# Running minima over whole rows in the segment stages of a four-layer graph network

**Profile.** One profiled execution on the slowest core, in us unless ns is written; L12 is line 12 of the kernel. 1 busy time (PEld: TensorE's weight loads), 2 busy tenths in 40 slices (PEclk: granted clock), 3 DMA queues, 4 the chain that ended last, 5 costly groups with the idle time before them and its releaser, 6 DMA issues.

```text
span 5768.8 us, 73843 instructions
## 1 busy us (share of the span) xinstructions
PE 3449.5 (60%) x22778; PEld 2134.0 (37%) x22779; DVE 4039.7 (70%) x6650; ACT 1882.1 (33%) x2462; POOL 3893.4 (67%) x2525
## 2 busy tenths in 40 slices
PE   1322222222215647776333677699888997888888
PEld 1322222222212212223332222244444444788888
DVE  5799889888949959998994899935220013556665
ACT  0000000000004439997441899910010113233334
POOL 0488888888888878998887899800446512667664
PEclk6555555555557769998555899999999998999999
DMA  9522222222239933434993344376646663434443
GB/s 409 182 1 1 1 1 1 1 1 1 1 71 353 344 99 103 108 90 143 325 325 93 109 107 107 87 260 247 226 158 239 227 234 121 119 117 129 129 118 96
DMA packets 507290, 790.27 MB, mean 137 GB/s; under 512 B 294190, under 2 KB 389789, under 8 KB 469401
## 3 DMA queue, kind: packets, MB, share of 16 engines
q1 hardware_dynamic: 336886, 750.71, 39.1%
q0 software_dynamic: 164128, 35.36, 8.6%
q10 hardware_dynamic: 6146, 2.68, 0.2%
HBM read 603.67 MB, written 165.59 MB: 133 GB/s over the span
## 4 chain that ended last, share of the span: by engine, by line
PE 30%; DVE 18%; POOL 16%; issue 16%; DMA 8%; another core or an unknown queue 6%; ACT 3%; SPq 1%; DVEq 0%; POOLq 0%; ACTq 0%
POOL edge_weight_and_count L722 16%; PE PS L793 15%; DVE tiles L1838 7%; PE PS L1182 6%; DVE feature_major L1778 5%; PE PS L1166 5%; DMA tiles<-edge_weight_and_count 5%; DVE tiles L1831 4%; PE PS L1161 2%; DMA copies_then_records<-edge_count 2%; PE PS L970 1%; ACT feature_major L1533 1%; DMA tiles<-edge_count 1%; PE PS L1031 1%
## 5 line engine op out<-in xcount | busy, mean ns | idle before, releaser
L743 POOL DMA_INDIRECT sorted_edges<-record_slot,place_slot x784 | 1630.2, 2079 | 277.0 <-issue 234.7
L722 POOL DMA_INDIRECT edge_weight_and_count<-weight_and_count,target x784 | 1234.7, 1575 | 448.0 <-issue 245.3
L781 POOL DMA_INDIRECT feature_major<-message_table,copies_then_records x480 | 575.1, 1198 | 492.9 <-DMA message_table<-node_major 210.2
L793 PE MATMUL PS<-tiles,node_major 128*128 128x448 f32 (+1 forms) x2100 | 837.4, 555 | 53.9 <-DMA tiles<-edge_weight_turned 21.1
L837 PE MATMUL PS<-consts,key_slot 128*128 128x128 f32 x798 | 198.5, 427 | 1011.2 <-DVE target L1641 575.5
L793 PE MATMUL PS<-tiles 128*64 128x392 f32 (+1 forms) x3200 | 630.6, 515 | 282.7 <-DVE tiles L1838 280.1
L1838 DVE SCALAR_TENSOR_TENSOR tiles<-tiles,copies_then_records 128x1568 f32<-128x1568 f32 (+1 forms) x400 | 698.5, 1780 | 35.5 <-issue 17.8
L762 POOL DMA_INDIRECT paired_edges<-copies_then_records,edges x328 | 325.7, 993 | 558.5 <-issue 438.2
L1778 DVE SCALAR_TENSOR_TENSOR feature_major<-tiles,s,feature_major 128x1600 f32<-128x1600 f32 (+3 forms) x384 | 679.4, 1843 | 18.1 <-ACT tiles L1348 17.5
L793 PEld LDWEIGHTS PS<-tiles,node_major 128*128 128x128 f32 (+1 forms) x2100 | 403.8, 196 | 447.6 <-issue 397.1
L837 PEld LDWEIGHTS PS<-consts,key_slot 128*128 128x128 f32 x798 | 154.2, 222 | 1034.4 <-DVE target L1641 588.7
(11 more groups left out here) (376 smaller groups left out, 4954.6 us busy)
## 6 DMA issues: line engine op xcount, KB each, us to landing
tiles<-edge_weight_turned SPq DMA_DIRECT2D x72, 1568.0 KB
tiles<-edge_count SPq DMA_DIRECT2D x72, 1568.0 KB
tiles<-edge_weight_and_count SPq DMA_DIRECT2D x48, 1600.0 KB
edge_weight_and_count<-feature_major SPq DMA_DIRECT2D x48, 1568.0 KB, 39.4
copies_then_records<-edge_count SPq DMA_DIRECT2D x192, 392.0 KB
tiles<-edge_weight_and_count SPq DMA_DIRECT2D x48, 1536.0 KB
feature_major<-types_and_sources SPq DMA_DIRECT2D x119, 512.0 KB
edge_weight_turned<-feature_major SPq DMA_DIRECT2D x48, 768.0 KB
```

Of the source, the lines that this page charges most:

```text
L722: nc.gpsimd.indirect_dma_start(out=edge_d, out_offset=bass.IndirectOffsetOnAxis(ap=idx[:, s, a:a + 1], axis=0), in_=pay[:, s, a, :], in_of ...
L743: nc.gpsimd.indirect_dma_start(out=rec_d, out_offset=bass.IndirectOffsetOnAxis(ap=place_slot[:, s, a:a + 1], axis=0), in_=rec_slot[:, s, a ...
L781: nc.gpsimd.indirect_dma_start(out=msg[i % GATHERED][:, a, :], out_offset=None, in_=table_d, in_offset=bass.IndirectOffsetOnAxis(ap=rec[:, ...
L793: return nc.tensor.matmul(out_ap, lhsT, rhs, start=start, stop=stop)
```

**Old kernel.**

| | us |
|---|---|
| median of 3 runs | 5752.65 |
| lowest and highest run | 5752.01, 5765.35 |
| profiled execution, its own time | 5770.54 |
| profiled execution, span | 5768.8 |
| VectorE busy | 4039.7 (70% of the span) |
| GpSimd busy | 3893.4 (67%) |
| TensorE busy | 3449.5 (60%) |
| ScalarE busy | 1882.1 (33%) |

**Reference program.**

```python
def gat_layer(x, W, a_s, a_d, b, src, dst):
    h = (x @ W).reshape(-1, H, C)                      # H = 4 heads, C = 32
    al_src = jnp.einsum('nhc,hc->nh', h, a_s)
    al_dst = jnp.einsum('nhc,hc->nh', h, a_d)
    e = jax.nn.leaky_relu(al_src[src] + al_dst[dst], NEG_SLOPE)
    m = jax.ops.segment_max(e, dst, num_segments=N)    # the segment stage prepares this
    m = jnp.where(jnp.isfinite(m), m, 0.0)
    w = jnp.exp(e - m[dst])
    denom = jax.ops.segment_sum(w, dst, num_segments=N)
    alpha = w / jnp.maximum(denom[dst], 1e-16)
    msg = h[src] * alpha[:, :, None]
    out = jax.ops.segment_sum(msg, dst, num_segments=N)
    return out.reshape(-1, H * C) + b
...
x = jax.nn.relu(gat_layer(x, W1, a_src1, a_dst1, b1, src, dst))
x = jax.nn.relu(gat_layer(x, W2, a_src2, a_dst2, b2, src, dst))
```

**Patch.** Each head's running minimum is taken once per tile over all 3,136 columns, not once per half. The masks of a tile lie side by side in one buffer of 3,136 columns, and there are two such buffers, used in turn by tiles; the second is the array `Df`. ScalarE's wait for the minima is now once per tile, for the tile two before. VectorE still takes tile 0 by halves. The loop runs over pairs of tiles (2 to 23), with tiles 0, 1 and 24 written out. On SyncE a nop stands between the waits and the transfer's issue.

```diff
--- before.py
+++ after.py
@@ -143,14 +143,15 @@
 def halves(eng, body):
 
 
-    for t in (0, slice(1, NT - 1), NT - 1):
-        if isinstance(t, int):
+    for t in range(2):
+        for u in range(2):
+            body(t, u, t)
+    with eng.Fori(2, NT - 2, 2) as i:
+        for s in range(2):
             for u in range(2):
-                body(t, u)
-        else:
-            with eng.Fori(t.start, t.stop) as i:
-                for u in range(2):
-                    body(i, u)
+                body(i + s, u, s)
+    for u in range(2):
+        body(NT - 1, u, 0)
 
 
 def by_bank(eng, body):
@@ -241,7 +242,7 @@
         A = [tiles[0:TP, s * NP:(s + 1) * NP] for s in range(3)]
         pair = [tiles[:, u * 3200:u * 3200 + 2 * (HALF[u].stop - HALF[u].start)].rearrange("p (n k) -> p n k", k=2)
                 for u in range(2)]
-        mask = [tiles[:, 6400 + u * 1600:6400 + u * 1600 + HALF[u].stop - HALF[u].start] for u in range(2)]
+        mask = [tiles[:, 6400:6400 + NP], Df]
         NM = sb("node_major", [TP, NT, D])
         edges = sb("edges", [TP, 3, EC], I32)
         srcI, dstI, typeI = (edges[:, k, :] for k in range(3))
@@ -414,7 +415,7 @@
         SIN = [H, Df, Sf]
 
         NM_ATT, NM_MSG = [1, 2], 3
-        SEG_ALL = [2 * HEADS * NT * (k + 1) for k in range(2)]
+        SEG_ALL = [HEADS * NT * (k + 1) for k in range(2)]
 
         PS = ctx.enter_context(nc.psum_tensor("PS", [128, CH + 1, 512], F32))
         BIG, SM = PS[:, 0:CH, :], PS[:, CH, :]
@@ -515,11 +516,13 @@
             def counts_out(t, u):
 
                 sp.wait_ge(S("count_copied"), t * 2 + (u + 1))
+                sp.nop(nofuse=True)
                 sp.dma_start(count_m[cols_of(t), HALF[u]], copy_out[u][0:rows_of(t), :]).then_inc(S(f"half_out{u}"), 16)
 
             def weights_out(t, u):
 
                 sp.wait_ge(S("weight_copied"), t * 2 + (u + 1))
+                sp.nop(nofuse=True)
                 n = rows_of(t)
                 d = slice(u * HB * TP, (u + 1) * HB * TP)
                 sp.dma_start(weight_m[d, cols_of(t)].rearrange("(d p) n -> p d n", p=TP),
@@ -530,7 +533,7 @@
 
             def stream_pairs(layer, out):
 
-                def body(t, u):
+                def body(t, u, s):
                     first = isinstance(t, int) and t == 0
                     if not first:
                         if layer == 0:
@@ -945,7 +949,7 @@
                     if t % 4 == 1 and t + 3 < NT:
                         turn_group(k, t // 4 + 1)
 
-            def degree(t, u):
+            def degree(t, u, s):
 
                 pe.wait_ge(S("count_copied"), t * 2 + (u + 1))
                 first, stop = isinstance(t, int) and t == 0, isinstance(t, int) and t == NT - 1
@@ -956,7 +960,7 @@
                               first, stop)
                 last.then_inc(S("deg_used"), 1)
 
-            def turn_weights(t, u):
+            def turn_weights(t, u, s):
 
                 pe.wait_ge(S(f"pair_in{u}"), t * 16 + 16 * (NT + 1))
                 if not (isinstance(t, int) and t == 0):
@@ -1340,12 +1344,12 @@
                     act.wait_ge(S("params"), 16 * n_loads)
 
 
-                def mask_pair(t, u):
+                def mask_pair(t, u, s):
                     act.wait_ge(S(f"pair_in{u}"), t * 16 + 16 * (NT * layer + 1))
-                    if not (isinstance(t, int) and t == 0):
-                        act.wait_ge(S("seg_step"), t * (2 * HEADS) + (2 * HEADS * NT * layer + HEADS * (u - 1)))
+                    if u == 0 and not (isinstance(t, int) and t < 2):
+                        act.wait_ge(S("seg_step"), t * HEADS + (HEADS * NT * layer - HEADS))
                     n = rows_of(t)
-                    A_(mask[u][0:n, :], pair[u][0:n, :, 1], ACT.Relu, bias=col("absent")[0:n, :], scale=-ABSENT).then_inc(S("mask_made"), 1)
+                    A_(mask[s][0:n, HALF[u]], pair[u][0:n, :, 1], ACT.Relu, bias=col("absent")[0:n, :], scale=-ABSENT).then_inc(S("mask_made"), 1)
                     first = isinstance(t, int) and t == 0 and u == 0
                     if layer == 0:
                         if not first:
@@ -1763,19 +1767,24 @@
                     dve.wait_ge(S("edge_values"), EC // GB + 2)
                     dve.wait_ge(S("count_done"), 1)
 
-                def body(t, u):
-                    dve.wait_ge(S("mask_made"), t * 2 + (2 * NT * layer + u + 1))
+                def body(t, u, s):
+                    first = isinstance(t, int) and t == 0
+                    if first:
+                        dve.wait_ge(S("mask_made"), 2 * NT * layer + u + 1)
+                        for h in range(HEADS):
+                            ins = v.tensor_scalar(seg[:, h, HALF[u]], mask[0][:, HALF[u]], s1[:, h:h + 1], None, ALU.subtract)
+                            if u:
+                                ins.then_inc(S("seg_step"), 1)
+                    if first or u == 0:
+                        return
+                    dve.wait_ge(S("mask_made"), t * 2 + (2 * NT * layer + 2))
                     n = rows_of(t)
                     for h in range(HEADS):
-                        part = seg[0:n, h, HALF[u]]
-                        if isinstance(t, int) and t == 0:
-                            v.tensor_scalar(part, mask[u], s1[:, h:h + 1], None, ALU.subtract).then_inc(S("seg_step"), 1)
-                            continue
                         c = t * HEADS + h
                         sc = s1[0:n, c:c + 1] if isinstance(t, int) else s1[:, bass.ds(c, 1)]
 
-                        dve.wait_ge(S("seg_step"), t * (2 * HEADS) + (2 * HEADS * NT * layer + (u - 2) * HEADS + h + 1))
-                        v.scalar_tensor_tensor(part, mask[u][0:n, :], sc, part, ALU.subtract, ALU.min).then_inc(S("seg_step"), 1)
+                        dve.wait_ge(S("seg_step"), t * HEADS + (HEADS * NT * layer - HEADS + h + 1))
+                        v.scalar_tensor_tensor(seg[0:n, h, :], mask[s][0:n, :], sc, seg[0:n, h, :], ALU.subtract, ALU.min).then_inc(S("seg_step"), 1)
                 halves(dve, body)
                 if layer == 0:
                     dve.wait_ge(S("loops_moved"), 16)
```

**Outcome.** The kernel now needs 1.8% more time.

The changed kernel takes 5861.25 us in the median (5851.37 to 5866.07 in 8 runs), the kernel before 5757.9 us (5741.18 to 5776.13 in 8 runs): a ratio of 1.0177, with a 95% interval of 1.0161 to 1.0192. The profiled execution took 5871.41 us, with a span of 5869.7 us against 5768.8. Ratios with an interval compare runs of the faster state alone, while medians are taken over all runs.

What follows compares the result with a forecast made beforehand. The prediction took VectorE to bound the first segment stage and transfers the second. From 5752.65 us, minus 3 in the first and plus 5 in the second gave about 5755 us, range 5740 to 5770.

Steps and rivals of the forecast that it cites:

- Half of the instructions goes: VectorE, segment stages: half of the running-minimum instructions removed, 0.15 us fixed each; four whole rows per tile take about 13.55 us.
- The first stage starts late and gains 3 us: First segment stage: whole rows begin after tile 1's second mask; 6.5 us gained by VectorE, half expected because of transfers.
- The second stage loses 5 us at its end: Second segment stage: transfers set the pace; tile 23's rows wait for its second mask, ending at 3084.5 instead of 3079.3.
- The sum: Whole kernel: 5752.65 - 3 + 5, about 5755 us, no difference beyond 0.3%; chance 0.78 for within.
- The strongest way to slower: First stage's transfers stay at 14.14 us per tile: about 7 us, plus 5 second stage, 8 collisions; 5773 us; slower 0.13.

**Why the prediction was wrong.**

The forecast was no difference, 5755 us with a range up to 5770; it came out 1.77% slower. The main cause is this: with whole rows VectorE's instructions are twice as long, GpSimd's scatters of the sorted edge records get in only as often as VectorE starts an instruction, and so the records are ready 271 us later and VectorE waits 265.0 us for them behind the second attention (265.7 us when the kernel was run again). With nothing but half-row instructions put back into the changed kernel, on the same chip, the time fell from 5859.1 to 5713.74 us, and the wait to 39.3 us.

- *Half of the instructions goes, with 0.15 us of fixed cost each, so a tile takes 13.55 us instead of 14.14.* Right: 13.58 us.
- *The first stage starts late and gains 3 us.* Right: it ended 2.6 us earlier, at a DMA share of 0.96 in the stretch shown.
- *The second stage loses 5 us at its end, since transfers set its pace.* Right in direction, too small: from tile 0's first subtraction to the memset behind the last minimum it took 376.8 us instead of 365.7, so 11 us more. 5.5 of them came at the end as forecast (the last minimum ended 27.5 us behind tile 23's second mask instead of 22.0), 5.6 ahead of that mask, for a reason that was not looked into; no run timed the added nops alone.
- *The sum: minus 3 us in the first stage, plus 5 in the second, and nothing else.* This is the step that failed. It priced VectorE, ScalarE, the transfers and TensorE, and had no term for GpSimd, although the stretches it read show GpSimd busy for 114.36 of 140 us and 232.38 of 280 us. GpSimd was not on the path that ended the kernel before: its last scatter started at 3728.0, 76 us before VectorE read the records (3804.2), and VectorE then waited 86.3 us more for a matrix product. The change took 146 scatters out of stretches of some 340 us in the two stages, the last one started 271 us later, and the slack was used up.
- *The strongest way to slower: transfers that cannot go faster, with collisions, 5773 us.* Its cause was not the one that came, and its price was 88 us short of the measured 5861.25.

The balance in the two profiles: VectorE reached the end of the second attention 62.3 us earlier than before (3714.5 against 3776.8), so the change had gained ahead of the wait. From there to the first reduction of the following product it took 307.4 us instead of 138.1, a loss of 169.3 us. The difference is 107.0 us, of which 6.1 came back later; the spans differ by 100.9. With every second scatter left out, and whole rows kept, the wait was gone, that distance was 137.6 us, and the kernel took 0.978 of the kernel before.

The loss is smaller than the wait, since the kernel before waits here too: 9 us behind the records VectorE needs a matrix product that TensorE begins when the second attention is over. It waited 86.3 us for that product and then 12.5 for TensorE's next result; in the changed kernel 0 and 3.0, and 265.0 - 86.3 - 9.5 = 169.2. The instruction that needs the product, in the kernel before, the changed one, and the changed one with half rows put back:

```profile
3899.84 1.85 DVE L1987 TENSOR_SCALAR feature_major<-feature_major,columns 128x3136 f32<-128x3136 f32 x1 [86.29 <-PE PS L875]
```

```profile
4016.24 1.85 DVE L1996 TENSOR_SCALAR feature_major<-feature_major,columns 128x3136 f32<-128x3136 f32 x1
```

```profile
3818.40 1.85 DVE L1998 TENSOR_SCALAR feature_major<-feature_major,columns 128x3136 f32<-128x3136 f32 x1 [45.69 <-PE PS L879]
```

With half rows put back the 39.3 us that VectorE waited for the records thus cost nothing: it waited 45.7 us for the product instead of 86.3, and the whole distance was 136.7 us.

That product was slower in the changed kernel, too. In the kernel before it ran in 132 us without a scatter beside it; in the changed kernel the same stretch of work took 260 us, with 182 scatters in it. Busy time of these stretches, before, changed, and changed with half rows put back, where 36 scatters ran beside the product:

```profile
3778.00:3910.00 132.00, 131.36 (x357) 67.06 (x358) 34.36 (x97) 5.33 (x9) 0.00 (x0) 0.98 0.78 278
```

```profile
3716.00:3976.00 260.00, 156.62 (x357) 72.53 (x357) 23.25 (x64) 5.06 (x9) 186.99 (x208) 0.76 0.42 140
```

```profile
3698.00:3830.00 132.00, 131.54 (x367) 67.71 (x368) 34.27 (x97) 5.15 (x9) 38.80 (x40) 0.99 0.80 281
```

TensorE has the same 357 instructions in the first two, but stands idle for 103 us in the second. For 14.7 us of this it waits for transfers of its own operand, and for 88 the trace names nothing. Scatters beside it are not enough to slow it, as the third stretch shows. Nor did this set the later end: this part of the product was over at 3976.1, and the records were read at 4006.9.

Still open is the 62.3 us gained ahead of the wait. 92.9 us of shorter passages from stage to attention (45.6 and 47.3) and 7.6 us of the first attention stand against 11.1 us of the longer second stage and 29.7 us of the second attention, with 2.6 us of the first stage on the gaining side. In the passages VectorE mostly waits for something that the trace doesn't name, and they differ by 62 us between two profiles of one and the same program on two chips, so no part of the change is shown to have caused the gain. The first passage took 21.8 to 26.5 us in the three profiles with whole rows in the first stage and 43.8 to 67.4 in the four with half rows there, for a reason that no run shows; the second has no such order (31.5 to 116.9 against 31.1 to 90.3). Whether the two mask buffers and the loops over pairs gain anything by themselves is thus not settled: with half rows in them the kernel took 0.988 of the kernel before (0.9837 to 0.9923) in one comparison, and 5785.39 against 5790.87 us, with runs from 5702 to 5832, in the other.

**What to carry to other kernels.**

Before making an engine's instructions fewer and longer, look for an engine that lives in the gaps between them, and follow its result to where it is awaited, however far behind: slack is the time between its last instruction and that reader, and also what the reader would then have waited for another engine. Here the records came 271 us later and their reader 62 us earlier. An estimate of the slack from the traces is 76 us to the reader, less 7.5 for reading the records back (4006.9 - 3999.4), plus the 86.3 and 9.5 us of waiting for TensorE that went away: some 165 us, which leaves 169 us of the 334. Buffers, loop form and instruction length are separate changes, to be timed apart.

**What the runs showed of the hardware.**

Beside VectorE instructions with two inputs in SBUF, GpSimd's indirect transfers kept VectorE's rhythm: 1.73 to 1.79 us apart beside half rows, 3.39 us beside whole rows, 1.29 us beside nothing. GpSimd's own small copies stretched in the first stage, too: one of 14 columns took 2.59 us beside whole rows and 1.00 beside half rows. The Trainium skill (SBUF — State Buffer, section "Who interferes with whom") says that a VectorE instruction with two SBUF inputs contends with a GpSimd instruction that reads SBUF; the traces agree with it in the segment stages, where one scatter, which takes its places from `place_slot` in SBUF, starts per VectorE instruction.

In the attention one scatter gets in not per VectorE instruction but per tile of four, 5.29 us apart in both kernels. From the timeline of the changed kernel in the first attention, GpSimd and then VectorE:

```profile
2127.06 4.98 POOL L747 DMA_INDIRECT sorted_edges<-record_slot,place_slot  x1 [0.30 <-issue]
2132.34 4.99 POOL L747 DMA_INDIRECT sorted_edges<-record_slot,place_slot  x1 [0.30 <-issue]
```

```profile
2127.69 3.48 DVE L1847 SCALAR_TENSOR_TENSOR tiles<-tiles,copies_then_records 128x1568 f32<-128x1568 f32 x2
2131.09 1.98 DVE L1840 SCALAR_TENSOR_TENSOR tiles<-feature_major,s 128x784 f32<-128x784 f32 x2
2132.98 3.48 DVE L1847 SCALAR_TENSOR_TENSOR tiles<-tiles,copies_then_records 128x1568 f32<-128x1568 f32 x2
```

The first of these scatters ends at 2132.04, half-way through the pair of instructions that starts at 2131.09, so where its first instruction ends and its second begins, and not at the other ends of instructions. What lets it in there and not elsewhere was not tried.
